# Attention: who sends the rows of score maxima, ScalarE or SyncE behind the stores of queries and keys

## The chip, the cores and the metric

The kernel runs on one NeuronCore of a Trainium2 chip. The metric is the device time of one execution in microseconds (us). Five engines take part, each with its own instruction stream, and they meet only at semaphores: TensorE (PE in the rows; PEld is its weight load), VectorE (DVE), ScalarE (ACT), GpSimd (POOL) and SyncE (SP). SyncE does no arithmetic here: it waits and issues DMA transfers.

## The reference, cut to what matters

The program is a chain of two layers; the change is in the third of its four stages, the self-attention of the second layer with low-rank updated weights:

```python
q = _split(lora_linear(x, Wq, bq, Bq, Aq))
k = _split(lora_linear(x, Wk, bk, Bk, Ak))
v = _split(lora_linear(x, Wv, bv, Bv, Av))
scores = jnp.einsum('bhqd,bhkd->bhqk', q, k) * SCALE
attn = jax.nn.softmax(scores, axis=-1)
out = jnp.einsum('bhqk,bhkd->bhqd', attn, v)
...
x = _layernorm(x + _L1_attn_ref(x, ...), axis=-1)
```

There are 4 batches of 1024 tokens, 512 channels and 16 heads of 32 channels. The softmax needs the maximum of each query's scores before the exponentials.

## The kernel before, in words

`attention_phase` works in 16 steps: 4 batches times 4 groups of 4 heads. A step has 32 units (`UNITS`); in a unit TensorE makes two score tiles of 128 keys by 512 queries (`score`, L2101) and ScalarE takes their exponentials (`exp`, L1837). Between them TensorE does, from a plan written out per unit, the weighted sums of values (L2114), the sums of probabilities (L2123, L2130), the projections of queries and keys for the step after the next (L2050) and the search for the maxima of the next step (`max_scores`, L2084, whose results VectorE reduces at L1935).

The maxima enter the scores as two extra rows of the operand `queries`: its rows 0 to 95 hold the split queries, rows 96 and 97 the negated maximum in a high and a low part, and `keys` holds constants there. So the first score of step n+1 needs both rows in place: TensorE waits there on `rows_stacked`, which counts the landing of two DMA transfers of 8 KB for each step. In what follows *send n* is this pair of transfers for step n; there are 16, and the first lies before the steps.

How a send comes about in step n for step n+1, at unit 29 (`R_UNIT`): TensorE turns the maxima into rows (`turn_maxes`, L2091), ScalarE makes the high part (L1854), VectorE the low part (L1940), and the two transfers are issued (L1847). They write rows 96 and 97 of the half of `queries` that the next step uses.

Apart from that, SyncE moves the projected queries and keys. For the step after the next, `store_qk` (L1673) writes them to a scratch in HBM with six transfers of 256 KB: three for queries and three for keys, each three behind a wait on `qk_split`, which GpSimd's last subtraction for them raises (`qk_low`, L1743). `stack_step` (L1659) reads the scratch back into `queries` and `keys` with four transfers, once the scores of the step before are done and the stores have landed (the waits at L1652 and L1655); `max_scores` waits for these loads. In SyncE's loop body for step n stand, in this order, `stack_step(n + 1)`, in some steps loads and stores of token rows, and `store_qk(n + 2)`.

Of the kernel before, what the change touches and what calls it, by code (L numbers as in the profile page):

```python
# [14 lines left out]
P = 128  # L15
# [11 lines left out]
def need(eng, sem, value):  # L27

    if isinstance(value, int) and value <= 0:
        return  # L30
    eng.wait_ge(sem, value)
# [10 lines left out]
def tokens_of(dram, c):  # L42

    return dram[bass.ds(c * CHUNK, CHUNK), :].rearrange("(t p) d -> p t d", p=P)
# [157 lines left out]
HEAD = D // HEADS  # L202
# [1194 lines left out]
def attention_phase(nc, x_in, x_out, ident, ones, w_hi, w_lo, bias_cols, biases, inverse, exp_scale, out_scale, x_tok):  # L1397
# [30 lines left out]
    R_UNIT = 29  # L1428
# [5 lines left out]
    def is_last(b):  # L1434
        return isinstance(b, int) and b == BATCH - 1

    def is_first(b):
        return isinstance(b, int) and b == 0
# [108 lines left out]
    with ExitStack() as stack:  # L1547
        def sbuf(name, shape, dtype=F32):
            return stack.enter_context(nc.sbuf_tensor(tag + name, shape, dtype))
# [4 lines left out]
        def sem(name):  # L1554
            return stack.enter_context(nc.semaphore(tag + name))
# [5 lines left out]
        queries = sbuf("queries", [ROWS, 2, G_HEADS, SEQ], F16)  # L1561
# [5 lines left out]
        max_rows = sbuf("max_rows", [MAXES, 2, P], F16)  # L1567
# [32 lines left out]
        buffer_seen = sem("buffer_seen")  # L1600
        stacked = ((sem("stacked00"), sem("stacked01")), (sem("stacked10"), sem("stacked11")))
        m_ready, maxed = sem("m_ready"), sem("maxed")
        rows_turned, rows_made, rows_split, rows_stacked = (sem("rows_turned"), sem("rows_made"), sem("rows_split"),
                                                            sem("rows_stacked"))
# [19 lines left out]
        def has_next(b, g):  # L1624
            return not (is_last(b) and g == GROUPS - 1)
# [4 lines left out]
        @block.sync  # L1630
        def _(sp):
            def load_rows(b, u):

                need(sp, x_turned, b * 2 * KT)
                if not is_first(b):
                    sp.sem_inc(buffer_seen, 1)
                    sp.wait_ge(stored[u], 16 * b)
                sp.dma_start(x_tok[:, u], tokens_of(x_in, b * HALVES + u)).then_inc(rows_loaded[u], 16)

            def load_skip(b, u):  # L1640

                if is_last(b):
                    sp.wait_ge(stored[u], 16 * BATCH)
                else:
                    sp.wait_ge(x_turned, (b + 2) * 2 * KT)
                sp.dma_start(x_tok[:, u], tokens_of(x_in, b * HALVES + u)).then_inc(skip_loaded[u], 16)

            def stack_step(n, use, parity):


                need(sp, scored, (n - 1) * SCORES)
                sp.sem_inc(buffer_seen, 1)  # L1652
                for which in range(2):
                    sp.wait_ge(qk_stored[parity][which], (use + 1) * STORES)
                    sp.sem_inc(buffer_seen, 1)  # L1655
                for pair in range(G_HEADS // PAIR):
                    for which, target in enumerate((queries, keys)):
                        heads = slice(PAIR * pair, PAIR * pair + PAIR)
                        sp.dma_start(target[0:3 * HEAD, parity, heads, :],  # L1659
                                     scratch[parity][which].rearrange("j r d s -> (r d) j s")[:, heads]  # L1660
                                     ).then_inc(stacked[parity][pair], 16)

            def store_qk(m, use, parity):


                if not (isinstance(m, int) and m < 2):
                    for pair in range(G_HEADS // PAIR):
                        sp.wait_ge(stacked[parity][pair], use * LOADS)
                        sp.sem_inc(buffer_seen, 1)
                for which, parts in enumerate(((qk_hi, qk_lo, qk_hi), (qk_hi, qk_hi, qk_lo))):  # L1670
                    sp.wait_ge(qk_split, 4 * m + which + 3)
                    for row, part in enumerate(parts):
                        sp.dma_start(scratch[parity][which][:, row], part[:, which]  # L1673
                                     ).then_inc(qk_stored[parity][which], 16)

            def store(b, u):
                sp.wait_ge(normed, b * TILES + (u + 1) * TT)
                sp.dma_start(tokens_of(x_out, b * HALVES + u), x_tok[:, u]).then_inc(stored[u], 16)

            for u in range(HALVES):  # L1680

                sp.sem_inc(stored[u], 16)
                sp.sem_inc(rows_loaded[u], 16)
            for n, bias in enumerate(biases):
                sp.dma_start(bias_rows[:, n], bias.rearrange("(o n) -> o n", o=1).partition_broadcast(P)
                             ).then_inc(biases_loaded, 16)
            store_qk(0, 0, 0)
            stack_step(0, 0, 0)
            store_qk(1, 0, 1)

            def body(b):
                for g in range(GROUPS):
                    n = b * GROUPS + g
                    parity = (g + 1) % 2
                    if has_next(b, g):
                        stack_step(n + 1, b * 2 + (g + 1) // 2, parity)
                    if g == 1:
                        for u in range(HALVES):
                            if not is_first(b):
                                store(b - 1, u)  # L1700
                            if not is_last(b):
                                load_rows(b + 1, u)
                    if g == GROUPS - 1:
                        for u in range(HALVES):
                            load_skip(b, u)
                    if not (is_last(b) and g >= GROUPS - 2):
                        store_qk(n + 2, b * 2 + g // 2 + 1, g % 2)

            over_batches(sp, body)
            for u in range(HALVES):  # L1710
                store(BATCH - 1, u)
                sp.wait_ge(stored[u], 16 * (BATCH + 1))
# [84 lines left out]
        def _(act):  # L1797
# [43 lines left out]
                act.wait_ge(z_made, n * HALVES + half + 1)  # L1841
                nc.scalar.copy(z_hi[:, g, half * CHUNK:(half + 1) * CHUNK], z[:]).then_inc(z_hi_made, 1)

            def stack_max(n, parity, part):
                act.wait_ge((rows_made, rows_split)[part], n + 1)
                row = 3 * HEAD + part
                act.dma_start(queries[row:row + 1, parity].rearrange("o j (t p) -> o (j t) p", p=P),  # L1847
                              max_rows[:, part]).then_inc(rows_stacked, 16)

            def max_rows_out(n, parity):  # L1850
                act.wait_ge(rows_turned, n + 1)

                need(act, rows_stacked, 32 * n)
                nc.scalar.mul(max_rows[:, 0], fill_ps[0:MAXES, 0:P], 1.0 / MAX_LIFT).then_inc(rows_made, 1)  # L1854
                stack_max(n, parity, 0)

            for t in range(2 * KT):
                x_high(0, t, spare_bank(t))
# [3 lines left out]
            for t in range(4):  # L1862
                qk_scaled(1, 1, t, fill_ps[:])
                qk_high(1, 1, 1, t)
            max_rows_out(0, 0)
            stack_max(0, 0, 1)

            def body(b):
                for g in range(GROUPS):
                    n = b * GROUPS + g  # L1870
                    plan = fill_plan(b, g)
                    for e in range(UNITS):
                        if e == R_UNIT and has_next(b, g):
                            max_rows_out(n + 1, (g + 1) % 2)
                        for i in range(PAIR):
                            exp(n, e, i)
                        if e == R_UNIT and has_next(b, g):
                            stack_max(n + 1, (g + 1) % 2, 1)
                        if has_previous(b, g) and e == z_unit(b, g, 1):
                            if g == 1 and not is_first(b):  # L1880
                                act.wait_ge(o_ready, b * TILES)
                            z_high(n - 1, 1, (g - 1) % GROUPS)
                        if e == z_unit(b, g, 0):
                            if g == 0 and not is_first(b):

                                act.wait_ge(o_ready, (b - 1) * TILES + TT)
                            z_high(n, 0, g)
                        for t in turns(b, g, e):
                            x_high(b + 1, t, spare_bank(t))
                        for kind, t, _, _, ends in plan[e][0] + plan[e][1]:  # L1890
                            if kind == "q" and ends:
                                qk_scaled(n + 2, (g + 2) % GROUPS, t, fill_ps[:])
                        for kind, t, _, _, ends in plan[e - 1][0] + plan[e - 1][1] if e else ():
                            if kind == "q" and ends:
                                qk_high(n + 2, b * 2 + (g + 1) // 2 + 1, g % 2, t)
# [446 lines left out]
```

## Time and profile before

| what | value |
|---|---|
| median of 3 runs | 2886.05 us (2884.86 to 2891.41) |
| the profiled execution, its own time | 2887.06 us |
| its span, first to last instruction | 2885.3 us |
| mean granted TensorE clock | 0.97 of full speed |
| TensorE busy | 2644.2 us, 92% of the span |
| VectorE, ScalarE, GpSimd busy | 1586.9, 1130.2, 959.9 us |
| TensorE waiting for DMA of keys and queries (L2084) | 24.5 us in 7 waits |
| TensorE waiting for DMA of maximum rows (L2101) | 9.3 us in 5 waits |

Times in the rows are counted from the span's start, which is 1.8 us less than the execution's time. The steps begin at 1093 us; the last begins at 2291 us. A row of the timeline names the engine (with a q for its sequencer, which issues transfers), the line, the operation, what it writes and reads, and in brackets the idle time before it and what ended that.

### The profile page before, as it was taken

The page shows a single profiled execution, that of the slowest core. Times are in us where ns is not written, and L with a number is a line of the kernel's source. Part 1 is how long each engine was busy: PE and PEld are TensorE (multiplying, and loading weights), DVE is VectorE, ACT ScalarE, POOL GpSimd, SP SyncE. Part 2 cuts the span into 40 slices and gives each one's busy share as a digit, 9 for nine tenths or more (in the row PEclk, how much of TensorE's full clock was granted, in tenths as well). Part 3 has the DMA queues.
Part 4 walks back from the last instruction along what each step waited for, and adds up shares of the span by engine and source line. Part 5 has one row for each costly group of instructions (what it writes and reads, how often), then busy time and mean ns, then how long its engine had stood idle before and what let it go on. Part 6 is the DMA issues. An engine that isn't in the chain of part 4 may idle for free. (4 is left out here: it accounts for less than half of the span.)

```text
span 2885.3 us, 36501 instructions
## 1 busy us (share of the span) xinstructions
PE 2644.2 (92%) x13043; PEld 1255.1 (44%) x13043; DVE 1586.9 (55%) x2104; ACT 1130.2 (39%) x1832; POOL 959.9 (33%) x544
## 2 busy tenths in 40 slices
PE   7999979999999668999998999998998877999998
PEld 5888855555555322232323223232322223444443
DVE  4788856444466555665565556665565522443343
ACT  2323222222222304666546645566455631222221
POOL 0000000000000205777666777568766760000000
PEclk9999989999999878999999999999999998999999
DMA  4133352100112111212022210213011103001100
GB/s 157 59 135 117 120 206 75 33 30 33 55 66 100 52 50 39 78 44 91 24 73 74 74 43 26 81 45 95 23 59 55 34 1 119 30 30 35 52 30 30
DMA packets 106720, 185.56 MB, mean 64 GB/s; under 512 B 12736, under 2 KB 29248, under 8 KB 106176
## 3 DMA queue, kind: packets, MB, share of 16 engines
q1 hardware_dynamic: 101952, 178.17, 18.9%
q10 hardware_dynamic: 4608, 5.31, 0.6%
q8 instruction: 93, 1.52, 0.2%
q14 instruction: 67, 0.55, 0.1%
HBM read 113.86 MB, written 69.34 MB: 63 GB/s over the span
## 5 line engine op out<-in xcount | busy, mean ns | idle before, releaser
L1837 ACT ACTIVATE att_probs<-att_score_ps,att_exp_scale 128x512 f32<-128x512 f32 x1024 | 645.5, 685 | 487.7 <-PE att_score_ps L2101 476.2
L1935 DVE TENSOR_REDUCE att_row_max<-att_max_ps 128x1 f32<-128x1024 f32 x512 | 608.5, 1218 | 323.1 <-PE att_max_ps L2084 321.9
L1737 POOL TENSOR_TENSOR att_prob_sums<-att_prob_sums,att_probs 128x1024 f32<-128x1024 f32 x256 | 599.3, 2357 | 57.9 <-ACT att_probs L1837 56.4
L2101 PE MATMUL att_score_ps<-att_queries,att_keys 98*128 98x512 f16 x1024 | 328.6, 389 | 56.2 <-ACT att_probs L1837 41.6
L2084 PE MATMUL att_max_ps<-att_keys,att_queries 96*128 96x512 f16 x1024 | 303.8, 387 | 48.3 <-DMA att_keys<-att_key_rows 24.5
L1137 POOL TENSOR_TENSOR ffn_var_eps<-ffn_moments,ffn_eps 128x4 f32<-128x4 f32 x16 | 5.2, 326 | 1022.0 <-DVE ffn_moments L1245 1022.0
L2114 PE MATMUL att_mix_ps<-att_probs,att_v 128*32 128x512 f32 x2048 | 271.5, 614 | 2.1 <-DVE att_z L1967 2.0
L2101 PEld LDWEIGHTS att_score_ps<-att_queries,att_keys 98*128 98x128 f16 x1024 | 81.0, 98 | 385.5 <-ACT att_probs L1837 235.8
L1733 POOL TENSOR_TENSOR att_prob_sums<-att_probs 128x1024 f32<-128x1024 f32 x64 | 150.0, 2358 | 260.2 <-ACT att_probs L1837 260.2
L1170 ACT ACTIVATE ffn_gated<-ffn_gate_ps,gate_scale 128x512 f32<-128x512 f32 x96 | 66.3, 690 | 398.1 <-PE ffn_up_ps L1349 395.1
L1279 DVE TENSOR_TENSOR ffn_hidden<-ffn_up_ps,ffn_gated 128x512 f32<-128x512 f32 x88 | 60.7, 690 | 260.8 <-ACT ffn_gated L1170 260.8
L1282 DVE SCALAR_TENSOR_TENSOR ffn_hidden<-ffn_up_ps,up_scale,ffn_gated 128x512 f32<-128x512 f32 x96 | 71.9, 748 | 220.9 <-ACT ffn_gated L1170 220.4
L1170 ACT ACTIVATE ffn_gated<-ffn_gate_ps 128x512 f32<-128x512 f32 x88 | 52.5, 597 | 349.0 <-PE ffn_up_ps L1349 349.0
L2050 PE MATMUL att_fill_ps<-att_x_hi,kept 128*128 128x512 f16 x480 | 167.8, 386 | 10.3 <-DVE att_sums_turned L1946 10.3
L2084 PEld LDWEIGHTS att_max_ps<-att_keys,att_queries 96*128 96x128 f16 x1024 | 95.3, 98 | 181.7 <-DVE att_row_max L1935 47.2
L1363 PE MATMUL ffn_down_ps<-w_down,ffn_hid_hi 128*128 128x512 f32 x384 | 166.3, 433 | 0.0
L1363 PE MATMUL ffn_down_ps<-w_down,ffn_hid_lo 128*128 128x512 f32 x384 | 151.8, 395 | 0.0
L1349 PE MATMUL ffn_gate_ps<-ffn_x_hi,w_gate_up 128*128 128x512 f16 x384 | 146.3, 381 | 1.5 <-DVE ffn_x_lo L1199 1.5
L1349 PE MATMUL ffn_gate_ps<-ffn_x_lo,w_gate_up 128*128 128x512 f16 x384 | 145.5, 379 | 0.0
L1349 PE MATMUL ffn_up_ps<-ffn_x_hi,w_gate_up 128*128 128x512 f16 x384 | 145.5, 379 | 0.0
L1349 PE MATMUL ffn_up_ps<-ffn_x_lo,w_gate_up 128*128 128x512 f16 x384 | 145.5, 379 | 0.0
L1349 PE MATMUL ffn_gate_ps<-ffn_x_hi,w 128*128 128x512 f16 x352 | 134.4, 382 | 1.4 <-DVE ffn_x_lo L1199 1.4
(213 smaller groups left out, 4485.1 us busy)
## 6 DMA issues: line engine op xcount, KB each, us to landing
rows<-after_stage SPq DMA_DIRECT2D x24, 1024.0 KB, 8.5
att_queries<-att_query_rows SPq DMA_DIRECT2D x32, 384.0 KB, 4.8
att_keys<-att_key_rows SPq DMA_DIRECT2D x32, 384.0 KB, 6.2
ret_x_t<-in_L_attn_x_T SPq DMA_DIRECT2D x8, 1024.0 KB, 7.5
ret_x_tok<-in_L_attn_x SPq DMA_DIRECT2D x8, 1024.0 KB, 5.5
after_stage<-kept SPq DMA_DIRECT2D x8, 1024.0 KB, 4.4
after_stage<-ffn_total SPq DMA_DIRECT2D x8, 1024.0 KB, 5.2
att_query_rows<-att_qk_hi SPq DMA_DIRECT2D x32, 256.0 KB
```

The costliest lines, as they stand in the source:

```text
L1170: nc.scalar.activation(gated[:, (u * HT + j) % 2], gate_ps[:, tile_slot(last and u == 1, u, j)], gate_function, scale=scale).then_inc(gate ...
L1282: nc.vector.scalar_tensor_tensor(out=hidden[:, m], in0=up_ps[:, up_slot], scalar=up_scale[:, j:j + 1], in1=gated[:, m], op0=ALU.mult, op1= ...
L1349: last = nc.tensor.matmul(bank[:, tile_slot(final, u, j)], weight[:, k, j * P:(j + 1) * P], part[:, u, k], start=(k == 0 and part is x_hi) ...
L1363: last = nc.tensor.matmul(down_ps[:, t], part[:, j % RING, t * P:(t + 1) * P], w_down[:, j], start=(j == 0 and part is hid_hi), stop=(j == ...
L1733: nc.gpsimd.tensor_tensor(sums, probs[:, 0, heads], probs[:, 1, heads], ALU.add).then_inc(pooled, 1)
L1737: nc.gpsimd.tensor_tensor(sums, sums, probs[:, kt % RING, heads], ALU.add).then_inc(pooled, 1)
L1837: nc.scalar.activation(probs[:, kt % RING, PAIR * pair + i], score_ps[:, i], ACT.Exp, scale=exp_scale[:, 0:1]).then_inc(exp_made, 1)
L1935: nc.vector.tensor_reduce(row_max[:, t:t + 1], max_ps[:, t % 2], AX.XY, ALU.max, negate=True).then_inc(maxed, 1)
L2050: last = nc.tensor.matmul(bank, w_parts[a][:, which, k, group * P:(group + 1) * P], x_parts[c][:, k, half * CHUNK:(half + 1) * CHUNK], sta ...
L2084: last = nc.tensor.matmul(max_ps[:, t % 2, kh], queries[0:3 * HEAD, parity, j, qt * P:(qt + 1) * P], keys[0:3 * HEAD, parity, j, kh * CHUN ...
L2101: nc.tensor.matmul(score_ps[:, i], keys[:, g % 2, j, kt * P:(kt + 1) * P], queries[:, g % 2, j, half * CHUNK:(half + 1) * CHUNK], start=Tr ...
L2114: last = nc.tensor.matmul(mix_ps[j * HEAD:(j + 1) * HEAD, :], v[:, kt, (G_HEADS * g + j) * HEAD:(G_HEADS * g + j + 1) * HEAD], probs[:, kt ...
```

## The change

The two transfers of a send are taken from ScalarE's stream and put into SyncE's, behind `store_qk(n + 2)` in the same body. SyncE waits for the high part and issues its transfer, then for the low part and issues its transfer. Nothing that is computed changes, nor the transfers themselves.

```diff
+            def stack_maxes(n, parity):
+                for part, done in enumerate((rows_made, rows_split)):
+                    sp.wait_ge(done, n + 1)
+                    sp.sem_inc(buffer_seen, 1)
+                    row = 3 * HEAD + part
+                    sp.dma_start(queries[row:row + 1, parity].rearrange("o j (t p) -> o (j t) p", p=P),
+                                 max_rows[:, part]).then_inc(rows_stacked, 16)
...
             store_qk(1, 0, 1)
+            stack_maxes(0, 0)
...
                     if not (is_last(b) and g >= GROUPS - 2):
                         store_qk(n + 2, b * 2 + g // 2 + 1, g % 2)
+                    if has_next(b, g):
+                        stack_maxes(n + 1, (g + 1) % 2)
...
-            def stack_max(n, parity, part):
-                act.wait_ge((rows_made, rows_split)[part], n + 1)
-                row = 3 * HEAD + part
-                act.dma_start(queries[row:row + 1, parity].rearrange("o j (t p) -> o (j t) p", p=P),
-                              max_rows[:, part]).then_inc(rows_stacked, 16)
...
                 nc.scalar.mul(max_rows[:, 0], fill_ps[0:MAXES, 0:P], 1.0 / MAX_LIFT).then_inc(rows_made, 1)
-                stack_max(n, parity, 0)
...
                         for i in range(PAIR):
                             exp(n, e, i)
-                        if e == R_UNIT and has_next(b, g):
-                            stack_max(n + 1, (g + 1) % 2, 1)
```

On ScalarE, this is unit 29 of the first step before the change (each row gives line, operation, output and input, and the semaphores that it waits for):

```order
L1837 ACTIVATE att_probs<-att_score_ps,att_exp_scale 128x512 [waits att_scored]
L1854 ACTIVATE att_max_rows<-att_fill_ps 32x128 [waits att_rows_stacked,att_rows_turned]
L1847 DMA att_queries<-att_max_rows 1x32x128 [waits att_rows_made]
L1837 ACTIVATE att_probs<-att_score_ps,att_exp_scale 128x512 [waits att_pooled,att_scored]
L1837 ACTIVATE att_probs<-att_score_ps,att_exp_scale 128x512 [waits att_scored]
L1847 DMA att_queries<-att_max_rows 1x32x128 [waits att_rows_split]
L1837 ACTIVATE att_probs<-att_score_ps,att_exp_scale 128x512 [waits att_pooled,att_weighed,att_scored]
```

And the same place with the change (lines moved by 6 to 12):

```order
L1849 ACTIVATE att_probs<-att_score_ps,att_exp_scale 128x512 [waits att_scored]
L1860 ACTIVATE att_max_rows<-att_fill_ps 32x128 [waits att_rows_stacked,att_rows_turned]
L1849 ACTIVATE att_probs<-att_score_ps,att_exp_scale 128x512 [waits att_pooled,att_scored]
L1849 ACTIVATE att_probs<-att_score_ps,att_exp_scale 128x512 [waits att_scored]
L1849 ACTIVATE att_probs<-att_score_ps,att_exp_scale 128x512 [waits att_pooled,att_weighed,att_scored]
```

The two issues and their waits are gone from between the exponentials. On SyncE, the second step's body (n = 1, the stores for step 3) before the change:

```order
L1673 DMA att_query_rows<-att_qk_hi 4x32x1024 [waits att_stacked10,att_stacked11,att_qk_split]
L1673 DMA att_query_rows<-att_qk_lo 4x32x1024
L1673 DMA att_query_rows<-att_qk_hi 4x32x1024
L1673 DMA att_key_rows<-att_qk_hi 4x32x1024 [waits att_qk_split]
L1673 DMA att_key_rows<-att_qk_hi 4x32x1024
L1673 DMA att_key_rows<-att_qk_lo 4x32x1024
L1659 DMA att_queries<-att_query_rows 96x2x1024 [waits att_scored,att_q_stored1,att_k_stored1]
L1659 DMA att_keys<-att_key_rows 96x2x1024
```

And with the change:

```order
L1673 DMA att_query_rows<-att_qk_hi 4x32x1024 [waits att_stacked10,att_stacked11,att_qk_split]
L1673 DMA att_query_rows<-att_qk_lo 4x32x1024
L1673 DMA att_query_rows<-att_qk_hi 4x32x1024
L1673 DMA att_key_rows<-att_qk_hi 4x32x1024 [waits att_qk_split]
L1673 DMA att_key_rows<-att_qk_hi 4x32x1024
L1673 DMA att_key_rows<-att_qk_lo 4x32x1024
L1682 DMA att_queries<-att_max_rows 1x32x128 [waits att_rows_made]
L1682 DMA att_queries<-att_max_rows 1x32x128 [waits att_rows_split]
L1659 DMA att_queries<-att_query_rows 96x2x1024 [waits att_scored,att_q_stored1,att_k_stored1]
L1659 DMA att_keys<-att_key_rows 96x2x1024
```

The send for step 2 now stands between the last store for step 3 and the loads for step 3, on SyncE and so in SyncE's DMA queue.

## Rows read from the trace of the kernel before

**Rows 1.** Busy time in step 2: stretch, engines, TensorE clock, DMA share, GB/s.

```profile
1237.56:1311.63 74.07, 67.52 (x389) 22.96 (x386) 47.18 (x49) 49.52 (x84) 53.79 (x27) 1.00 0.18 50
```

**Rows 2.** TensorE's waits for loads of keys: total us, times, longest us.

```profile
PE att_max_ps L2084 <- DMA att_keys<-att_key_rows: 24.5, 7, 14.1
...
PE att_max_ps L2084 <- issue: 2.0, 1, 2.0
```

**Rows 3.** ScalarE around send 2, timeline: start us, length us, what.

```profile
1232.76 0.53 ACTq L1847 DMA_DIRECT2D att_queries<-att_max_rows  x1
...
1233.38 0.69 ACT L1837 ACTIVATE att_probs<-att_score_ps,att_exp_scale 128x512 f32<-128x512 f32 x1 [0.66 <-PE att_score_ps L2101]
```

**Rows 4.** The 32 transfers of maximum rows on ScalarE's queue, issue to landing.

```profile
DMA to landing us min/median/max: 1.8/2.9/5.3
```

**Rows 5.** SyncE: key stores for step 3, then its loads, timeline.

```profile
1235.82 1.05 SPq L1673 DMA_DIRECT2D att_key_rows<-att_qk_hi  x2
1236.92 0.60 SPq L1673 DMA_DIRECT2D att_key_rows<-att_qk_lo  x1
1247.22 0.34 SPq L1659 DMA_DIRECT2D att_queries<-att_query_rows  x1
```

**Rows 6.** The middle of these stores; columns as in rows 1.

```profile
1240.00:1246.00 6.00, 5.95 (x49) 4.14 (x46) 3.67 (x6) 5.54 (x11) 1.00 (x1) 1.00 0.26 102
```

**Rows 7.** TensorE, first score of steps 2, 3, 6, 7, 10, 11 and 14.

```profile
1237.56 0.60 PE L2101 MATMUL att_score_ps<-att_queries,att_keys 98*128 98x512 f16 x2
...
1311.63 0.61 PE L2101 MATMUL att_score_ps<-att_queries,att_keys 98*128 98x512 f16 x2 [0.68 <-DMA att_queries<-att_max_rows]
...
1563.38 0.60 PE L2101 MATMUL att_score_ps<-att_queries,att_keys 98*128 98x512 f16 x2 [0.67 <-DMA att_queries<-att_max_rows]
...
1640.59 0.83 PE L2101 MATMUL att_score_ps<-att_queries,att_keys 98*128 98x512 f16 x2
...
1894.98 0.39 PE L2101 MATMUL att_score_ps<-att_queries,att_keys 98*128 98x512 f16 x1 [1.33 <-DMA att_queries<-att_max_rows]
...
1969.08 0.39 PE L2101 MATMUL att_score_ps<-att_queries,att_keys 98*128 98x512 f16 x1 [0.72 <-DMA att_queries<-att_max_rows]
...
2221.41 0.39 PE L2101 MATMUL att_score_ps<-att_queries,att_keys 98*128 98x512 f16 x1
```

**Rows 8.** SyncE, first load after the stores, at steps 3, 6, 7, 10, 11 and 14.

```profile
1315.76 0.31 SPq L1659 DMA_DIRECT2D att_queries<-att_query_rows  x1
...
1573.37 0.34 SPq L1659 DMA_DIRECT2D att_queries<-att_query_rows  x1
...
1644.54 0.31 SPq L1659 DMA_DIRECT2D att_queries<-att_query_rows  x1
...
1904.29 0.34 SPq L1659 DMA_DIRECT2D att_queries<-att_query_rows  x1
...
1973.50 0.32 SPq L1659 DMA_DIRECT2D att_queries<-att_query_rows  x1
...
2229.89 0.34 SPq L1659 DMA_DIRECT2D att_queries<-att_query_rows  x1
```

**Rows 9.** SyncE's waits for the stores' landing: total us, times, longest.

```profile
SPq L1655 <- DMA att_key_rows<-att_qk_lo: 66.4, 10, 9.5
```

**Rows 10.** Two stretches at the half clock; columns as in rows 1.

```profile
1726.42:1729.83 3.41, 3.00 (x14) 0.73 (x18) 0.00 (x0) 1.27 (x2) 0.00 (x0) 0.50 0.94 226
...
2235.01:2241.83 6.82, 6.36 (x19) 1.61 (x20) 3.58 (x3) 1.59 (x3) 4.82 (x3) 0.50 1.05 322
```

**Rows 11.** TensorE, first scores of units 0 and 1: step 8, then step 12.

```profile
1726.83 1.03 PE L2101 MATMUL att_score_ps<-att_queries,att_keys 98*128 98x512 f16 x2 [2.10 <-issue]
...
1730.63 0.60 PE L2101 MATMUL att_score_ps<-att_queries,att_keys 98*128 98x512 f16 x2
...
2055.27 0.68 PE L2101 MATMUL att_score_ps<-att_queries,att_keys 98*128 98x512 f16 x2
...
2057.74 0.60 PE L2101 MATMUL att_score_ps<-att_queries,att_keys 98*128 98x512 f16 x2
```

More of the change, by code:

```diff
@@ L1842, in z_high, with max_rows_out @@
                 nc.scalar.copy(z_hi[:, g, half * CHUNK:(half + 1) * CHUNK], z[:]).then_inc(z_hi_made, 1)
-            def stack_max(n, parity, part):
-                act.wait_ge((rows_made, rows_split)[part], n + 1)
-                row = 3 * HEAD + part
-                act.dma_start(queries[row:row + 1, parity].rearrange("o j (t p) -> o (j t) p", p=P),
-                              max_rows[:, part]).then_inc(rows_stacked, 16)
-            def max_rows_out(n, parity):
+            def max_rows_out(n):
                 act.wait_ge(rows_turned, n + 1)
@@ L1864, in _ @@
                 qk_high(1, 1, 1, t)
-            max_rows_out(0, 0)
-            stack_max(0, 0, 1)
+            max_rows_out(0)
             def body(b):
@@ L1873, in body @@
                         if e == R_UNIT and has_next(b, g):
-                            max_rows_out(n + 1, (g + 1) % 2)
+                            max_rows_out(n + 1)
                         for i in range(PAIR):
                             exp(n, e, i)
-                        if e == R_UNIT and has_next(b, g):
-                            stack_max(n + 1, (g + 1) % 2, 1)
                         if has_previous(b, g) and e == z_unit(b, g, 1):
```

## The prediction

> **What bounds the kernel now.** I read the views in this order. First the busy times of a step of attention: in step 2 TensorE works 67.5 of 74.1 us at full clock, ScalarE and GpSimd about 50 and 54 [rows 1]. TensorE is the bound, so time that it stands still is lost almost one for one, unless it would have stood still a little later anyway. Second its waits: it loses 24.5 us waiting for the loads of keys, 14.1 of them in one wait ahead of the first step [rows 2]. The others, 24.5 - 14.1 = 10.4 us, lie a few units into steps, and so does one of 2.0 us that the view puts down to "issue"; together 12.4 us. Third the timeline around a send: on ScalarE the issue takes 0.53 us, and the next exponential starts 0.66 us after the engine fell idle [rows 3]. Fourth SyncE's stores, where the send will stand [rows 5], and what its queue does meanwhile [rows 6]. Last, for each step, the time of its first score [rows 7] and the time at which the stores ahead of it have landed, read from SyncE's next instruction, which waits for just that [rows 5, 8].
>
> **What the change removes.** At unit 29 ScalarE no longer issues the first transfer between making the high part and the next exponential. That exponential can start as soon as its score is there, about 0.66 us sooner [rows 3], and TensorE, which waits for it there, gains as much at best. The second issue lies beside an exponential that is already running, so I count nothing for it. There are 15 sends inside the steps: 15 x 0.66 = 9.9 us is the most that can be had, and nothing the least. It only counts where the next step does not wait for something else.
>
> **What it adds.** Both transfers now stand in SyncE's queue behind up to six stores of 256 KB. What happens to a small transfer behind stores is not in the trace; what the stores do is. The three key stores for step 3 are issued from 1235.82 to 1237.52, and have landed when SyncE goes on at 1247.22, so 11.4 us after the first issue [rows 5]. In the middle of it the DMA engines are busy 0.26 of their time, which is four of sixteen, and move 102 GB/s [rows 6]; 3 x 256 KB at that rate are 7.7 us. So the stores run one after another on a quarter of the engines. A send alone lands in 1.8 us, and in at most 5.3 us on ScalarE's own queue while stores are under way [rows 4].
>
> The lower bound of the send's new landing is thus 1.8 us after issue, which would cost nothing; the upper one is the landing of the last store. I take the upper one: a transfer of 32 pieces that is spread over all engines has parts on the four that work off the stores, and these parts stand behind the stores already queued; the semaphore needs all parts. The spreading over all engines is a reading of the trace's single packets and of no row shown, so it is left as the step that can fail.
>
> Here the Trainium skill has two rules that disagree for this change. "DMA: Bandwidth & Descriptors", section "Issuing engines are not separate DMA queues", says that transfers started by different engines run on the same DMA engines and interleave, and that issuing from several only saves the sequencer's time to start them; by that alone the move costs nothing and the sum would be the 9.9 us of gain. The same page's section "Queues, rings and completion order" says that SP and ACT each own one ring on every DMA engine, that a ring is worked off in order, and that a DMA engine alternates between rings; by that, ScalarE's sends slip in between the stores and SyncE's cannot, and the sum is the one below. Rows 4 agree with the second: 5.3 us at most beside stores that take 11.4.
>
> **Which sends are hit.** SyncE finds the stores not yet landed at ten of its waits, by 66.4 us in total [rows 9]. One of the ten lies before the first step, and two belong to sends 0 and 1, where the stores end so near the step's start that I count nothing. Seven are left. In each, the step's first score can now come no sooner than the stores land. Landing less the first score before [rows 5, 7, 8]:
>
> step 2: 1247.22 - 1237.56 = 9.7; step 3: 1315.76 - 1311.63 = 4.1; step 6: 1573.37 - 1563.38 = 10.0; step 7: 1644.54 - 1640.59 = 3.9; step 10: 1904.29 - 1894.98 = 9.3; step 11: 1973.50 - 1969.08 = 4.4; step 14: 2229.89 - 2221.41 = 8.5. Together 49.9 us.
>
> The stores themselves don't come sooner: they wait for GpSimd's subtraction of the projected keys, and the change leaves GpSimd's stream alone. Behind the sends SyncE has the loads for the step after. They wait for the same stores, so the sends in front of them hold up nothing.
>
> **What is given back.** The loads of keys that TensorE waits for a few units into a step come right after those stores. When the step begins only at the stores' landing, these waits are gone: 12.4 us, as above, less than the 49.9 and in the same steps. In the seven sends that are not hit (15 less the seven and send 1) ScalarE's 0.66 us counts: 4.6 us. In the eight others it only lengthens the wait.
>
> **The clock.** A standstill of TensorE lowers its granted clock. At the start of step 8 it had stood 2.1 us and ran at half clock from 1726.42 to 1729.83 [rows 10]; its first unit took 1730.63 - 1726.83 = 3.80 us, against 2057.74 - 2055.27 = 2.47 in step 12, which starts without a wait at full clock [rows 11]: 1.3 us lost. A wait of step 14 is followed by a longer stretch, 6.36 us of work at half clock, so 3.2 us lost [rows 10]. Each of the seven stalls costs between these two; the work at a step's start is that of step 8, the stalls are longer, so I take 2.0, 14 us in all. The stretch of step 14 goes with its wait: 3.2 us back.
>
> **The sum.** 49.9 - 12.4 - 4.6 + 14.0 - 3.2 = +43.7 us. On the profiled execution, 2887.06 us (span 2885.3), that is 2930.8. The median of the runs shown is 1.0 us lower, so 2929.8: 2930 us, 1.5% slower.
>
> Bounds: if each stall is 1 us shorter than read (7), all 9.9 us of ScalarE come through and the clock costs nothing, 49.9 - 7 - 12.4 - 9.9 - 3.2 = +17.4, 2903. If each is 1 us longer, ScalarE's gain comes to nothing, nothing is given back by the clock and each stall costs 3.2, 49.9 + 7 - 12.4 + 22.4 = +66.9, 2953.
>
> **Rivals.** A measurement of this kernel tells about 0.2% (5.8 us) from no change.
>
> *The sends pass the stores* (chance 0.06, faster). If a small transfer gets at the DMA engines beside the stores although it shares their queue, it lands as today, and what stays is ScalarE's gain: 9.9 us at most, 2876. It decides once a send lands within about 4 us of its issue while three stores are queued. For it: twelve of sixteen DMA engines are idle then [rows 6]. Against it: the send needs all its parts, and the stores in the same queue visibly go one after the other [rows 5, 6].
>
> *TensorE had slack* (0.03, no change). The seven stalls could vanish in other waits of the step, so that 2886 stays. That would take some 45 us of idle time in the steps concerned; step 2 has 74.1 - 67.5 = 6.6 us in all [rows 1], part of which I have counted already.
>
> *Half the lateness* (0.04, slower by 8 to 17 us, about 2898). The stores' landing as SyncE sees it may lie after the moment at which the four engines take the send, if landing is reported late; then each long stall shrinks by several us.
>
> *The clock stays down* (0.07, slower). If after each long stall TensorE runs at half clock far into the step, each costs 5 us or more, and the time is 2960.
>
> The forecast itself, stalls of about the size read, has 0.80. From these: faster by over 0.2% 0.06, within 0.2% 0.03, slower by over 0.2% 0.91. The range 2903 to 2953 is that of the forecast's bounds; it leaves out about 2 in 10.
>
> **What would show it.** In the profile after, TensorE's waits at the scores (L2101 before) for the rows of maxima should grow from a few us to about 50, in nine waits or fewer, four of them of 8 to 10 us; the waits for loads of keys should shrink by about 10 us; the longest time from issue to landing of a send should rise from 5.3 to 8 us or more; the gap on ScalarE at unit 29 should go. A half-clock stretch should follow each of the seven stalls. The prediction is wrong if sends still land in under 5.5 us, or if they land late and the steps get no longer.

## The result and the profile after

The changed kernel takes 2933.78 us (median of 4 runs, 2932.64 to 2934.54) against 2887.1 us for the kernel before in the same set of runs (4 runs, 2884.86 to 2891.41). The ratio is 1.0162, with a 95% interval of 1.0149 to 1.0175: 1.6% slower. The profiled execution has a span of 2930.8 us, 45.5 us more than before, at a mean clock of 0.962.

The first view to read is again TensorE's waits. Each row gives total us, times and the longest; the first is the wait for exponentials before the change, the others are after it:

```profile
PE att_score_ps L2101 <- ACT att_probs L1837: 41.6, 99, 1.5
...
PE att_score_ps L2103 <- DMA att_queries<-att_max_rows: 72.9, 9, 11.8
PE att_score_ps L2103 <- ACT att_probs L1849: 32.0, 99, 0.6
...
PE att_max_ps L2086 <- DMA att_keys<-att_key_rows: 14.3, 1, 14.3
```

Waits for the send rose from 9.3 us in 5 waits to 72.9 in 9. The waits for loads of keys [rows 2] shrank to the one ahead of the first step, 14.3 us, and the "issue" row of 2.0 us is gone. The waits for ScalarE's exponentials fell from 41.6 to 32.0 us.

The timeline of SyncE at the stores for step 3 answers to [rows 5]. The two transfers of send 2 now stand between the last store and the loads:

```profile
1237.38 1.05 SPq L1673 DMA_DIRECT2D att_key_rows<-att_qk_hi  x2
1238.47 0.62 SPq L1673 DMA_DIRECT2D att_key_rows<-att_qk_lo  x1
1239.21 2.05 SPq L1682 DMA_DIRECT2D att_queries<-att_max_rows  x2
1249.04 0.33 SPq L1659 DMA_DIRECT2D att_queries<-att_query_rows  x1
```

SyncE goes on at 1249.04, when the stores have landed, 11.7 us after their first issue (11.4 before). The send was issued by 1241.26. TensorE's timeline shows when it was there:

```profile
1249.35 1.03 PE L2103 MATMUL att_score_ps<-att_queries,att_keys 98*128 98x512 f16 x2 [10.89 <-DMA att_queries<-att_max_rows]
1250.32 1.94 PE L2116 MATMUL att_mix_ps<-att_probs,att_v 128*32 128x512 f32 x8
...
1253.31 0.60 PE L2103 MATMUL att_score_ps<-att_queries,att_keys 98*128 98x512 f16 x2
```

The first score of step 2 starts 0.3 us after SyncE sees the last store landed; TensorE had stood still for 10.89 us. Then the first unit takes 1253.31 - 1249.35 = 3.96 us, where [rows 11] has 2.47 without a stall. The other stalls of the seven, in the order of [rows 7] from step 3 on, are 5.74, 11.84, 5.79, 11.83, 5.83 and 10.89 us; step 1 has one of 3.16. Over all sends, the time from issue to landing, which [rows 4] gives as 5.3 us at most, is now

```profile
DMA to landing us min/median/max: 1.8/3.5/8.8
```

ScalarE, on the other hand, does what was hoped for. In its timeline the exponential no longer waits behind an issue [rows 3]; it starts while the high part is being finished:

```profile
1234.01 0.27 ACT L1860 ACTIVATE att_max_rows<-att_fill_ps 32x128 f16<-32x128 f32 x1 [0.52 <-PE att_fill_ps L2093]
1234.22 2.44 ACT L1849 ACTIVATE att_probs<-att_score_ps,att_exp_scale 128x512 f32<-128x512 f32 x4
```

Last the clock, by stretches (us, busy time and count of each engine, TensorE clock, DMA share, GB/s): the whole of step 2, then the half-clock stretch around its start, which takes in the rest of the stall ahead of it and most of its first unit, and the same at step 14.

```profile
1249.35:1327.20 77.85, 68.92 (x386) 23.16 (x386) 47.20 (x49) 49.32 (x83) 53.15 (x26) 0.96 0.14 41
...
1242.42:1252.66 10.24, 3.31 (x14) 0.73 (x18) 0.00 (x0) 1.27 (x2) 0.00 (x0) 0.50 0.38 121
2266.42:2280.08 13.66, 5.22 (x20) 0.86 (x20) 0.00 (x0) 1.30 (x3) 0.00 (x0) 0.50 0.49 144
```

During the stall the granted clock falls to 0.50, its lower level, and 3.3 and 5.2 us of work at that level follow before it rises again.

### The profile page after: what moved, and what is told of

Its sections match the earlier page's. It is cut to its first block and busy times, and to the rows that moved or that the text cites. A ratio compares the mean times of both kernels' runs of the same rounds, so it can differ in the third digit from the quotient of the medians.

```text
span 2930.8 us, 36533 instructions
## 1 busy us (share of the span) xinstructions
PE 2648.3 (90%) x13043; PEld 1255.7 (43%) x13043; DVE 1587.0 (54%) x2104; ACT 1129.4 (39%) x1832; POOL 959.8 (33%) x544
## 5 line engine op out<-in xcount | busy, mean ns | idle before, releaser
L2103 PE MATMUL att_score_ps<-att_queries,att_keys 98*128 98x512 f16 x1024 | 329.6, 390 | 110.3 <-DMA att_queries<-att_max_rows 72.9
L2116 PE MATMUL att_mix_ps<-att_probs,att_v 128*32 128x512 f32 x2048 | 278.6, 629 | 2.1 <-DVE att_z L1969 2.0
```

What stands on the lines that cost most here:

```text
L2103: nc.tensor.matmul(score_ps[:, i], keys[:, g % 2, j, kt * P:(kt + 1) * P], queries[:, g % 2, j, half * CHUNK:(half + 1) * CHUNK], start=Tr ...
L2116: last = nc.tensor.matmul(mix_ps[j * HEAD:(j + 1) * HEAD, :], v[:, kt, (G_HEADS * g + j) * HEAD:(G_HEADS * g + j + 1) * HEAD], probs[:, kt ...
```

## The experiments

The theory after the result, called the queue theory: a send lands only when the stores ahead of it in SyncE's queue have drained, and the stores are slow because they run on four of the sixteen DMA engines. Two rivals: the stream theory, by which SyncE comes to the sends late and the stores' speed is of no matter (send 2 was issued from 1239.21, though its high part was made at 1234.28), and the bandwidth theory, by which sends and stores merely share the DMA engines. All ratios are to the kernel before on the same chip in the same set of runs; the change itself has 1.0162.

**Stores over all DMA engines.** The scratch gets another layout, so that a store's target is 128 equal rows instead of 4 blocks of 32:

```diff
-(G_HEADS, 3, HEAD, SEQ), F16,
+(G_HEADS, HEAD, 3, SEQ), F16,
...
-scratch[parity][which].rearrange("j r d s -> (r d) j s")[:, heads]
+scratch[parity][which].rearrange("j d r s -> (d r) j s")[:, heads]
...
-sp.dma_start(scratch[parity][which][:, row], part[:, which]
+sp.dma_start(scratch[parity][which][:, :, row].rearrange("j d s -> (j d) s"), part[:, which]
```

> The changed kernel, with the stores of queries and keys laid out so that each can run on all DMA engines instead of four (the scratch holds head, channel, part, token; the order of the 96 contracted rows changes, the result does not). Queue theory (a send lands when the stores ahead of it in SyncE's queue have drained): the three key stores drain in 2 to 3 us instead of 7.7, the nine waits at the first score of a step shrink from 72.9 us to under 20, the waits for loads of keys stay away, and the time falls below the kernel before, to 2868 to 2876 us. Stream theory (SyncE reaches the sends late, behind its wait for GpSimd, and how long stores take is of no matter): the waits stay above 50 us and the time above 2915. Bandwidth theory (sends only share the DMA engines with the stores, whatever the order): about half of the waits goes, 2900.

Measured: 2846.67 us, ratio 0.988 (0.9853 to 0.9907). The stores for step 3 on SyncE, and then a stretch in the middle of them (columns as in [rows 6]):

```profile
1212.78 0.80 SPq L1673 DMA_DIRECT2D att_key_rows<-att_qk_hi  x2
1213.61 0.46 SPq L1673 DMA_DIRECT2D att_key_rows<-att_qk_lo  x1
1214.19 1.15 SPq L1682 DMA_DIRECT2D att_queries<-att_max_rows  x2
1218.11 0.33 SPq L1659 DMA_DIRECT2D att_queries<-att_query_rows  x1
```

```profile
1214.80:1216.00 1.20, 0.00 (x0) 0.00 (x0) 0.00 (x0) 0.00 (x0) 0.26 (x1) 1.00 0.79 282
```

The DMA engines are busy 0.79 of the time and move 282 GB/s, where [rows 6] has 0.26 and 102; the stores are there 5.3 us after their first issue instead of 11.4. TensorE's waits:

```profile
PE att_score_ps L2103 <- DMA att_queries<-att_max_rows: 11.2, 5, 4.5
PE att_max_ps L2086 <- DMA att_keys<-att_key_rows: 3.0, 1, 3.0
```

The sends are where the change put them, and 61.7 of the 72.9 us of waiting are gone. That rules out the stream theory for all but the rest: SyncE still issues send 2 behind the key stores, 4.5 us after its high part, and that step keeps a stall of 4.53 us. The time fell by some 20 us more than the 2868 to 2876 expected. The place is ahead of the first step, whose first score comes at 1074.9 us instead of 1094.9: there too TensorE waited for stores to drain. The 14.3 us became 3.0 and the wait for send 0 went from 6.9 to 3.1; the other 5 us were not traced.

**One store more ahead of each send.**

```diff
+                if not (isinstance(n, int) and n == 0):
+                    need(sp, spilled, 16 * (n - 1))
+                    sp.sem_inc(buffer_seen, 1)
+                    sp.dma_start(spill[:, 0], bias_rows[:, 1]).then_inc(spilled, 16)
                 for part, done in enumerate((rows_made, rows_split)):
```

> The changed kernel with one more store of 256 KB, of constant data to a place that nobody reads, in SyncE's queue ahead of each send but the first, on the same four DMA engines. Queue theory: each send that lands behind stores lands 2.5 us later, eight times, +20 us: 2950 to 2958 us, the longest issue to landing rises from 8.8 to about 11. Stream theory: only the issue of 0.6 us is added, +5 us: 2939. Bandwidth theory: less than 2 us for each, since twelve engines are free: 2936 to 2945.

Measured: 2956.16 us, ratio 1.0247 (1.0219 to 1.0276), so 0.85% or 24 us above the change. TensorE's waits for the send, and the first score of step 2 in its timeline:

```profile
PE att_score_ps L2111 <- DMA att_queries<-att_max_rows: 95.0, 9, 14.7
```

```profile
1252.96 1.03 PE L2111 MATMUL att_score_ps<-att_queries,att_keys 98*128 98x512 f16 x2 [13.68 <-DMA att_queries<-att_max_rows]
```

The stall of 10.89 us became 13.68, and each of the eight grew by 2.6 to 2.9 us. One store of 256 KB at [rows 6]'s 102 GB/s is 2.6 us. So a send pays for every store ahead of it in full, though the sends' bytes are few and twelve DMA engines stand idle. That is the queue's order and not shared bandwidth. The longest issue to landing is 10.6 us, only 1.8 more, because SyncE also issued later: behind the extra store the two transfers of send 2 took 2.92 us to issue. The later issue does not explain the stall: SyncE goes on at 1249.70, when the key stores have landed, and the send, with one store more ahead of it, lets TensorE start 3.3 us after that, where the change has 0.3.

**Sends between query and key stores.** In the second and third step of each batch, whose sends are the late ones, the send goes ahead of the key stores:

```diff
                 for which, parts in enumerate(((qk_hi, qk_lo, qk_hi), (qk_hi, qk_hi, qk_lo))):
+                    if which == 1 and amid is not None:
+                        amid()
                     sp.wait_ge(qk_split, 4 * m + which + 3)
...
-                        store_qk(n + 2, b * 2 + g // 2 + 1, g % 2)
-                    if has_next(b, g):
+                        store_qk(n + 2, b * 2 + g // 2 + 1, g % 2,
+                                 (lambda: stack_maxes(n + 1, (g + 1) % 2)) if g in (1, 2) else None)
+                    if has_next(b, g) and (g in (0, 3) or is_last(b) and g >= GROUPS - 2):
```

> The changed kernel with the sends between the query stores and the key stores in the second and third steps of each batch, which make the sends that are late; elsewhere as in the change. Queue theory: a send passes the key stores, and only query stores that are still under way can hold it: the waits at the first score fall from 72.9 us to under 30, the waits for loads of keys come back with about 10 us or more, since the key stores now sometimes wait for the send, and the time is 2884 to 2896 us. If a send on SyncE's queue is slow whatever stands ahead of it: no change, 2934.

Measured: 2901.86 us, ratio 1.0068 (1.0041 to 1.0095), more than the 2884 to 2896 expected.

```profile
PE att_max_ps L2089 <- DMA att_keys<-att_key_rows: 31.9, 5, 14.5
PE att_score_ps L2106 <- DMA att_queries<-att_max_rows: 21.6, 5, 7.0
```

A send on SyncE with nothing ahead of it is fast: send 7 lands 1.9 us after its issue, and the waits at the first score fell to 21.6 us. Sends 6, 10 and 14, with query stores issued within 5 us ahead of them, still took 6.6 to 7.5 us. But now the key stores stand behind the send. Those for step 4 went out at 1305.66, 3.4 us after the 1302.24 at which GpSimd had finished their data, and a few units into step 3 TensorE waited 5.5 us for the loads. The waits for keys came back with 31.9 - 14.5 = 17.4 us, more than I had expected, and the kernel stays slower than before. Whatever order one queue gives to these transfers, somebody waits.

**TensorE kept busy through the stalls.** In place of standing still, it multiplies constants into a score bank that is about to be overwritten:

```diff
                 if e == 0 and i == 0:
+                    if g in (2, 3):
+                        pe.wait_ge(exp_made, n * SCORES)
+                        for _ in range(40 if g == 2 else 16):
+                            nc.tensor.matmul(score_ps[:, 0], w_hi[:, 0, 0, 0:P], w_hi[:, 0, 0], start=True, stop=True)
                     pe.wait_ge(rows_stacked, 32 * (n + 1))
```

> The changed kernel, in which TensorE multiplies constants into a score bank that is about to be overwritten (40 products of 512 columns, 8.6 us, at the start of the third step of each batch, 16, 3.5 us, at that of the fourth) while it would stand waiting for the send. If the half clock behind each stall is what makes the first unit take 4.0 to 4.5 us instead of 2.4 (12.6 us over the seven stalls), the clock stays up, the first units return to about 2.5 and the time falls by 8 to 12 us, to 2922 to 2926. If these units are slow for another reason (loads that run at the same time, engines starting up together), the time stays at 2934.

Measured: 2930.71 us, ratio 1.0164 (1.0137 to 1.0191): no gain that can be told, where 8 to 12 us were expected. It was a poor test. The stalls were not filled: 1.9 to 2.8 us of standing still were left in all seven. Steps 2, 3 and 14 had first units of 2.4 us, steps 6, 7, 10 and 11 still 3.7 to 4.0. And the last step, which has no stall, got 3.5 us of idle products. So the same with 48 products in the third step of a batch and 22 in the fourth, but none in the last step (the expectation calls the run above the fourth-from-last):

```diff
-                    if g in (2, 3):
+                    if g == 2 or g == 3 and not (isinstance(n, int) and n == STEPS - 1):
...
-                        for _ in range(40 if g == 2 else 16):
+                        for _ in range(48 if g == 2 else 22):
```

> The fourth-from-last idea done properly: the changed kernel with TensorE multiplying constants through nearly the whole stall (48 products in the third step of each batch, 22 in the fourth, none in the last batch's fourth, which has no stall). In the experiment with 40 and 16 products, stalls of 2.0 to 2.8 us were left in the loop's steps and their first units still took 3.7 to 4.0 us, while the three units whose clock stayed up took 2.4; and 3.5 us of products were added to a step without a stall. If the half clock is the cause of the slow first units, all seven now take about 2.5 us and the time falls by 10 to 14 us from the change's, to 2920 to 2924. If the time that the clock gives back is lost again further on, 2930 to 2934.

Measured: 2924.1 us, ratio 1.0136 (1.0121 to 1.0152), 0.26% or 7.5 us below the change; the two intervals overlap slightly, so the gain is small against the noise. The timeline of TensorE at step 2, and then at step 8; below it the first unit of step 2 as a stretch, columns as in [rows 6]:

```profile
1237.37 10.53 PE L2102 MATMUL att_score_ps<-kept 128*128 128x512 f16 x48
1248.10 0.60 PE L2106 MATMUL att_score_ps<-att_queries,att_keys 98*128 98x512 f16 x2 [0.20 <-DMA att_queries<-att_max_rows]
...
1250.49 0.60 PE L2106 MATMUL att_score_ps<-att_queries,att_keys 98*128 98x512 f16 x2
...
1749.39 0.60 PE L2106 MATMUL att_score_ps<-att_queries,att_keys 98*128 98x512 f16 x2 [2.11 <-issue]
...
1754.68 1.07 PE L2119 MATMUL att_mix_ps<-att_probs,att_v 128*32 128x512 f32 x3 [3.00 <-issue]
...
1758.25 1.04 PE L2106 MATMUL att_score_ps<-att_queries,att_keys 98*128 98x512 f16 x2
```

```profile
1248.10:1250.49 2.39, 2.39 (x18) 0.53 (x18) 0.00 (x0) 1.26 (x2) 0.00 (x0) 1.00 0.64 182
```

All seven first units now take 2.4 us, as 1250.49 - 1248.10 shows for step 2, though the send comes no sooner. Each runs at a granted clock of 1.00, where those of the change begin at 0.50, while the DMA engines are busy with the loads for 0.64 of the time. So the clock, not something that starts up with the step, made them slow. The gain is less than expected in part because step 8, where the loop over batches turns round, has an extra gap of 3.0 us put down to "issue", and its first unit takes 8.9 us instead of 3.9. Why this gap came with the added products is open.

**ScalarE's gain by itself.** In the kernel before, both issues go behind the two exponentials:

```diff
                 nc.scalar.mul(max_rows[:, 0], fill_ps[0:MAXES, 0:P], 1.0 / MAX_LIFT).then_inc(rows_made, 1)
-                stack_max(n, parity, 0)
...
                         if e == R_UNIT and has_next(b, g):
+                            stack_max(n + 1, (g + 1) % 2, 0)
                             stack_max(n + 1, (g + 1) % 2, 1)
```

> The kernel before, in which ScalarE issues both transfers of a send behind the two exponentials of unit 29 instead of one ahead of them and one behind. It tests the 0.66 us a send that the prediction put on ScalarE, by itself and without SyncE's queue. If that gap is on TensorE's path: TensorE's gap of 1.3 to 1.4 us in unit 29 shrinks to about 0.64 in 15 steps, 9.6 us, less about 0.6 us each in the five steps whose first score waits for the send, since the second transfer is issued later: 2879 to 2883 us against 2886. If it is covered: no change within 0.2%.

Measured: 2883.47 us, ratio 1.000 (0.999 to 1.001), the second of the two cases.

```profile
PE att_score_ps L2102 <- ACT att_probs L1837: 34.0, 106, 0.6
PE att_max_ps L2085 <- DMA att_keys<-att_key_rows: 25.0, 6, 14.1
PE att_score_ps L2102 <- DMA att_queries<-att_max_rows: 15.8, 8, 5.9
```

The waits for exponentials fall from 41.6 to 34.0 us, 7.6 us, as they should. But the waits for the send rise from 9.3 to 15.8, 6.5 us: the step ends sooner and its successor waits longer for a send that crawls beside the stores. In these two waits, what ScalarE gives is taken back nearly whole; that it is the stores that take it is tested by the last run below.

**Fast stores with the sends on ScalarE**, as before and then behind the exponentials. These are the first experiment's edit on the kernel before, and the same with the edit just shown.

> The kernel before, sends on ScalarE, with the stores laid out over all DMA engines as in the first experiment. It separates what the faster stores give by themselves: the waits for loads of keys inside steps (12.4 us), most of the waits for the send (9.3 us), half-clock stretches behind them, and some 20 us ahead of the first step, where the first experiment's first score came at 1075 instead of 1095 us: 2845 to 2855 us. If the first experiment owed its time to the sends on SyncE, this one stays above 2865.

Measured: 2845.22 us, ratio 0.9871 (0.9856 to 0.9886), the same as the first experiment's 0.988. Fast stores take away nearly all of both waits; the send that is left waiting is the first:

```profile
PE att_score_ps L2101 <- ACT att_probs L1837: 41.5, 99, 1.5
PE att_score_ps L2101 <- DMA att_queries<-att_max_rows: 6.6, 1, 6.6
PE att_max_ps L2084 <- DMA att_keys<-att_key_rows: 2.2, 1, 2.2
```

> The stores laid out over all DMA engines, and the sends on ScalarE behind the two exponentials: both gains, and no send behind stores or behind GpSimd. In the first experiment five first scores still waited 11.2 us for the send, since SyncE issued it behind the key stores; here these waits fall to under 6 us. 2836 to 2846 us, the fastest of all. If a send on SyncE is as good once stores are fast, it is the same as the first experiment, 2847.

Measured: 2833.09 us, ratio 0.9824 (0.9811 to 0.9838): the fastest of all and under the 2836 to 2846 expected, 1.8% below the kernel before, and about 0.5% below the run above.

```profile
PE att_score_ps L2102 <- ACT att_probs L1837: 33.4, 103, 0.6
PE att_score_ps L2102 <- DMA att_queries<-att_max_rows: 6.3, 1, 6.3
```

With fast stores ScalarE's 8.1 us (41.5 - 33.4) are no longer eaten by a longer wait for the send, and now the edit that did nothing alone is worth having. Between the two profiled executions only 2.1 us of span show (2840.6 and 2838.5): the profiled one is the slowest of its five, 2840.27 us against 2832.42 to 2833.96 of the others. The timed runs carry the verdict, and how their 12 us divide over the waits no trace shows.

## Why the prediction was right, and which of its terms missed

**The bound and the direction.** The move makes the kernel slower because the sends wait behind the stores. 2930 us were forecast; 2933.78 were measured, within the range of 2903 to 2953.

**The landing of a send.** Of the two bounds, 1.8 us after issue and the last store's landing, the upper was taken. It was right: the first score starts 0.3 us after SyncE sees the stores landed, a faster drain removes the wait, and one more store adds 2.6 to 2.9 us. The step that was left as the one that can fail, that a send has parts on the four engines of the stores, held too. In the trace of the kernel after, the semaphore `rows_stacked` records 32 landings for send 2, 16 for each transfer: 24 come by 1243.77 us, and the last eight from 1248.19 to 1249.31, when the stores have landed. That is what twelve free engines of sixteen and four with stores ahead would give. All seven stalled sends have such a gap after the 24th, of 3.4 to 4.9 us. A store raises its semaphore five times, once just after its issue and so four times for data, and in the run with the other layout sixteen times.

The Trainium skill's "DMA: Bandwidth & Descriptors", section "Queues, rings and completion order", says that a DMA engine works off each issuing engine's ring in order, and these landings agree. The Trainium skill's section "Issuing engines are not separate DMA queues" on that page, by which only issue time is at stake, would have given a faster kernel, and the measured 1.0162 decides against it for a small transfer behind large ones. Why the stores hold four engines is told by the Trainium skill, same page, section "Why a DMA increments its semaphore by 16 and not by 1": a transfer takes the largest number of engines up to 16 that divides the slowest dimension of both its access patterns, here 4 and 128. The run with 128 rows, and 0.79 instead of 0.26 of the engines, agrees.

**Which sends are hit, and by how much.** One term that missed in size is the lateness. "Together 49.9 us" was worked out against the first scores of the kernel before. Measured, waits for the send rose by 72.9 - 9.3 = 63.6 us, and those for the exponentials fell by 41.6 - 32.0 = 9.6, together +54.0; the sum had 49.9 - 4.6 = +45.3, which is 8.7 us too little. Send 1, counted as nothing, stalls 3.16 us, and the wait at send 0 grew by 1.0 (5.9 to 6.9). The seven stalls add up to 62.8 us against some 58 by the sum: 49.9, the 3.4 of waiting that four of these steps had already [rows 7], and 0.66 for each. The waits of "about 50" us, "four of them of 8 to 10 us", named as what the profile would show, left out those last two and the wait at send 0: it shows 72.9, and the four long ones are 10.9 to 11.8.

**What is given back.** 12.4 us were forecast; the waits for keys and the "issue" row went from 26.5 to 14.3, so 12.2. ScalarE's gain of up to 9.9 us came as 9.6, and as forecast only the steps without a stall could keep it.

**The clock.** The other mis-sized term: +14.0 - 3.2 = +10.8 us. The 14.0 were about right. Each of the seven stalls has a first unit of 4.0 to 4.5 us, 12.8 us more in all than seven of 2.39, and these go when TensorE is kept busy. Too small was the 3.2 given back, since TensorE's busy time over the whole span rose only from 2644.2 to 2648.3, by 4.1 us. The kernel before had three more stretches at half clock, in step 6 and just ahead of steps 7 and 14, that the change removed or merged into a stall's:

```profile
1579.65:1583.06 3.41, 3.41 (x10) 1.22 (x8) 2.45 (x2) 0.00 (x0) 2.34 (x2) 0.50 0.47 105
1637.67:1641.08 3.41, 3.41 (x16) 0.47 (x12) 0.00 (x0) 1.29 (x3) 1.56 (x1) 0.50 0.27 99
2217.94:2221.35 3.41, 3.41 (x14) 0.33 (x10) 0.00 (x0) 1.41 (x3) 0.68 (x1) 0.50 0.27 102
```

At full clock that work would take half as long, so 5.1 us come back that the sum did not count. One new stretch of 3.41 us at 1720.29 takes 1.7 of it back, and 2.3 us fell away behind the last step (489.64 to 487.37), where nothing was changed; the rest lies in small differences. The first of the three follows a wait for keys of 2.32 us, the others waits of 1.44 and 1.27 us for the exponential of unit 29; that these waits lowered the clock is likely, and no run tried it. 54.0 - 12.2 + 4.1 = 45.9, close to the 45.5 us by which the span grew. So the lateness was 8.7 us too low and the clock 6.7 us too high, and that the total came out within 4 us is in good part luck, since they nearly cancel.

**The rivals.** The sends did not pass the stores (8.8 us to landing, 10.6 with one store more). TensorE had no slack for it: the span grew by 45.5 us. Landings are not reported late enough to halve the stalls, which came out longer than read. And the clock rose again within the first unit or two.

## What to carry to other kernels

Before a small, urgent transfer is moved to an engine "that only waits anyway", look at what that engine's queue will hold at that moment and how long it takes to drain; it is the transfer's new latency, however few bytes it has. Look at the DMA share while a large transfer runs: a flat 0.26 says that it uses a quarter of the engines, and the layout of its target may be all that is wrong. And a gain on one engine that measures as nothing may be worth trying again once the wait that swallowed it is gone.

## What the runs showed of the hardware that was not expected

Issuing is slower behind stores that have not drained: the two transfers of send 2 took 2.05 us to issue behind slow stores (longest single issue 2.42 us), 2.92 with one store more, 1.15 us behind fast ones. And a store laid out over all DMA engines is also cheaper to issue: three key stores take 1212.78 to 1214.07, 1.3 us, against 1235.82 to 1237.52, 1.7 us [rows 5], and the first query store ahead of them, which has no store just in front of it, 0.34 us against 0.51.
